# Turning the row maxima with a DMA transpose instead of TensorE and ScalarE, in an attention and feed-forward kernel

**Trace summary.** The page is one execution under the profiler, slowest core; times in us unless marked ns, Lnnn a source line. Parts: engine busy times, 40 slices in busy tenths (PEclk is TensorE's granted clock), DMA queues, the critical chain, the costliest instruction groups (busy, mean ns, idle before and its releaser), DMA issues.

```text
span 1393.7 us, 32314 instructions
## 1 busy us (share of the span) xinstructions
PE 1358.3 (97%) x12616; PEld 398.1 (29%) x12616; DVE 1299.4 (93%) x1285; ACT 1210.5 (87%) x2414; POOL 781.2 (56%) x1048
## 2 busy tenths in 40 slices
PE   8899999999999999999999999999999999999997
PEld 6122222222222222222222222222222222222223
DVE  6989999999999999999999999999999999999945
ACT  3278999899998999998998999989999999999993
POOL 5632473757647475655745576474756547363343
PEclk9589999999999999999999999999999999999999
DMA  5223041611334131431316213251323413121111
GB/s 159 69 48 77 20 91 31 155 44 54 89 70 110 36 105 40 108 97 35 76 43 150 52 53 90 56 117 44 91 48 84 91 40 75 45 84 38 48 33 46
DMA packets 133323, 99.06 MB, mean 71 GB/s; under 512 B 78548, under 2 KB 119380, under 8 KB 131732
## 3 DMA queue, kind: packets, MB, share of 16 engines
q1 hardware_dynamic: 133028, 96.87, 28.3%
q10 hardware_dynamic: 144, 0.13, 0.0%
HBM read 46.01 MB, written 24.63 MB: 51 GB/s over the span
## 4 chain that ended last, share of the span: by engine, by line
PE 79%; DVE 9%; ACT 7%; issue 2%; POOL 2%; DMA 1%; SPq 1%; DVEq 0%; ACTq 0%; POOLq 0%
PE pv L1260 34%; PE smax L1238 32%; DVE row_max L1670 6%; ACT probs L1099 5%; PE ring L1494 3%; PE ring L1288 3%; PE ring L1458 3%; PE ring L1501 2%; ACT heads L1167 1%; PE ring L1440 1%; PE ring L1472 1%; ACT rot_in L1076 1%; DMA alpha_sb<-in_L_ffn_alpha 0%; DMA q_rows<-max_rows 0%; DMA inv_rows<-inv_sums_dram 0%
## 5 line engine op out<-in xcount | busy, mean ns | idle before, releaser
L1670 DVE TENSOR_REDUCE row_max<-smax 128x1 f32<-128x1024 f32 x1024 | 1188.5, 1215 | 48.3 <-PE smax L1238 43.6
L1099 ACT ACTIVATE probs<-ring 128x512 f32<-128x512 f32 x2048 | 1101.1, 598 | 96.1 <-PE ring L1288 72.8
L1288 PE MATMUL ring<-q_rows,k_rows 50*128 50x512 f16 x2048 | 639.4, 384 | 2.0 <-DMA q_rows<-max_rows 1.9
L1238 PE MATMUL smax<-k_rows,q_rows 48*128 48x512 f16 x2048 | 629.9, 388 | 9.1 <-DVE row_max L1670 6.9
L1260 PE MATMUL pv<-probs,v_cols 128*32 128x256 f32 (+1 forms) x7096 | 626.0, 425 | 6.1 <-ACT heads L1167 6.1
L1238 PEld LDWEIGHTS smax<-k_rows,q_rows 48*128 48x128 f16 x2048 | 114.8, 94 | 472.4 <-DVE row_max L1670 258.2
L1260 PEld LDWEIGHTS pv<-probs,v_cols 128*32 128x32 f32 x7096 | 139.8, 108 | 346.6 <-issue 191.7
L1288 PEld LDWEIGHTS ring<-q_rows,k_rows 50*128 50x128 f16 x2048 | 131.7, 93 | 53.5 <-ACT probs L1099 46.5
L645 POOL TENSOR_TENSOR attnT<-pairs,inv_rows 128x512 f32<-128x512 f32 x31 | 39.6, 1276 | 189.5 <-DMA inv_rows<-inv_sums_dram 189.5
L984 POOL TENSOR_SCALAR row_unit<-row_max 128x16 f32<-128x16 f32 x64 | 16.8, 262 | 148.8 <-ACT max_parts L1111 148.6
L331 POOL TENSOR_SCALAR sf_nm<-sf_bn 128x4 f32<-128x4 f32 x15 | 3.4, 228 | 88.3 <-DVE sf_bn L1665 88.3
(11 more groups left out here) (216 smaller groups left out, 996.3 us busy)
## 6 DMA issues: line engine op xcount, KB each, us to landing
q_stage_dram<-q_parts SPq DMA_DIRECT2D x48, 256.0 KB, 2.6
q_rows<-q_stage_dram SPq DMA_DIRECT2D x30, 384.0 KB, 5.4
res<-in_L_attn_x SPq DMA_DIRECT2D x16, 512.0 KB, 4.2
pairs<-heads SPq DMA_DIRECT2D x63, 128.0 KB
inv_rows<-inv_sums_dram SPq DMA_DIRECT2D x31, 256.0 KB
out<-res SPq DMA_DIRECT2D x15, 512.0 KB, 3.9
x_in<-in_L_attn_x SPq DMA_DIRECT2D x7, 1024.0 KB, 6.8
k_rows<-k_stage_dram SPq DMA_DIRECT2D x62, 96.0 KB, 3.3
```

Of the source, the lines that this page charges most:

```text
L1099: eng.activation(probs[:, s % PSLOTS, j, :], ring[:, (h.base + n) % RING, :], ACT.Exp, scale=score_unit).then_inc(ring_read, 1)
L1238: mm = eng.matmul(smax[:, side, c, :], q_rows[at:to, qc, kv * KVP + jp, qt * P:(qt + 1) * P], k_rows[at:to, kv, c * 512:(c + 1) * 512], st ...
L1288: eng.matmul(ring[:, (h.base + n) % RING, :], k_rows[at:to, g, kt * P:(kt + 1) * P], q_rows[at:to, h.qc, g * KVP + j // 2, :], start=True, ...
L1670: eng.tensor_reduce(row_max[:, g % 2, at:at + 1], smax[:, side, :, :].rearrange("p c n -> p (c n)"), AX.X, ALU.max).then_inc(max_read, 1)
```

**Old kernel.**

| | before |
|---|---|
| median of three runs | 1392.54 us |
| profiled execution, its own time | 1395.69 us |
| its span | 1393.7 us |
| TensorE matmuls (PE) busy | 1358.3 us, 97% |
| VectorE (DVE) busy | 1299.4 us, 93% |
| ScalarE (ACT) busy | 1210.5 us, 87% |
| GpSimd (POOL) busy | 781.2 us, 56% |
| chain that ended last | PE 79%, DVE 9%, ACT 7% |

**Task.**

```python
q = x @ Wq; k = x @ Wk; v = x @ Wv        # k, v repeated 4 times over the heads
q = _rope(q, cos, sin); k = _rope(k, cosk, sink)
scores = jnp.einsum('bhqd,bhkd->bhqk', q, k) / jnp.sqrt(jnp.float32(D))
p = jax.nn.softmax(scores, axis=-1)
o = jnp.einsum('bhqk,bhkd->bhqd', p, v)
# ... attention returns o @ Wo; the layer:
x = x + _layernorm(attn(_layernorm(x)))
x = x + _layernorm(ffn(_layernorm(x)))    # ffn: ternary weight * alpha, plus bias
```

**Patch.** The parts of the maxima are no longer turned on TensorE and copied out by ScalarE (the job MT, at the end of every step with s % 8 = 5). SyncE's queue issues a DMA transpose of 128 columns, which hold the 32 of the parts and zeros, waits until it has landed, and then issues the two row moves as before; the place of this in the queue's program is step s % 8 = 4. The spread of the inverse sums that stood at step 4 stands at step 5, behind them.

```diff
-TURN = (-LEAD) % KT + 1
+TURN = (-LEAD) % KT
-INVERT, SPREAD, SCALED = {22: 0, 4: -1}, {22: 0, 4: -1}, {25: 0, 7: -1}
+INVERT, SPREAD, SCALED = {22: 0, 4: -1}, {22: 0, 5: -1}, {25: 0, 7: -1}
...
-        out = [("MT", s // KT)] if self.turns(s) else []
+        out = []
...
-        max_parts = sb("max_parts", [P, 2, 2, MROWS, KVP * ST], F16)
-        max_rows = sb("max_rows", [MROWS * G * ST, 2, P], F16)
+        max_cols = sb("max_cols", [P, 2, P], F16)
+        max_parts = max_cols[:, :, 0:MROWS * G * ST].rearrange("p a (r m n) -> p a r m n", r=2, m=MROWS)
+        max_rows = sb("max_rows", [P, 2, P], F16)
...
                         qc, g = nxt // HKV % 2, nxt % HKV
-                        eng.wait_ge(ring_read, h.done("MT", s // KT))
+                        nth = h.group0 + s // KT + 1
+                        at_least(eng, max_loaded, (nth - 1) * 32)
+                        eng.wait_ge(max_split, (nth + 1) * 2)
+                        eng.dma_start_transpose(max_rows[:, nxt % 2:nxt % 2 + 1, :], max_cols[:, nxt % 2, :]).then_inc(max_turned, 16)
+                        eng.wait_ge(max_turned, (nth + 1) * 16)
...
+            eng.memset(max_cols[:, :, :], 0.0).then_inc(consts, 1)
...
-                if h.scores:
-                    eng.wait_ge(ring_full, h.done("MT", g - 3) if g >= 3 else h.base)
+                at_least(eng, max_turned, (nth - 1) * 16)
...
-                    if kind == "MT":
-                        par = (a[0] + 1) % 2
-
-                        at_least(eng, max_loaded, (h.group0 + a[0]) * 32)
-                        move(max_rows[:, par, :], src[0:MROWS * G * ST, 0:P // 2].bitcast(F16))
-                    elif kind == "XT":
+                    if kind == "XT":
...
-                    if kind == "MT":
-                        nth = h.group0 + a[0] + 1
-                        par = (a[0] + 1) % 2
-                        eng.wait_ge(max_split, (nth + 1) * 2)
-                        mm = eng.transpose(dst[0:MROWS * G * ST, 0:P // 2].bitcast(F16),
-                                           max_parts[:, par, :, :, :].rearrange("p r m n -> p (r m n)"),
-                                           ident_h[:, :])
-                    elif kind == "XT":
+                    if kind == "XT":
```

More of the change, by code:

```diff
@@ L219, in jobs_behind @@
     def jobs_behind(self, s, i):
[L221 to L225, removed]
+        return self.jobs(s) if i == (1 if self.scores else 3) else []
     def ring_free(self, n):
@@ L383, in sandwich_kernel @@
         max_scaled = sem("max_scaled")
+        max_turned = sem("max_turned")
         max_loaded = sem("max_loaded")
@@ L1774 @@
 RAISED = 1
-CONSTS = 8
+CONSTS = 9
 CONSTS_FIRST = 6
```

**Effect.** New time over old: 1.0543, so slower.

The changed kernel takes 1470.22 us in the median of four runs (1464.52 to 1471.45), beside 1393.17 us for the kernel before on the same chip: a ratio of 1.0543, with a 95% interval of 1.0526 to 1.056. It is 77 us slower. The profiled execution has a span of 1462.4 us, against 1393.7 us before.

The account below looks back on a forecast made before the run. The prediction took TensorE (97% busy) and VectorE (93%) as the bound. It summed 1392.5 - 9 + 27 = 1410 us, less some 8 us of catching up, to 1402 us, range 1383 to 1412.

Parts of the forecast that it names:

- the price of the held projection: First output projection in 15 groups overlapping an epilogue: TensorE held 1.8 us each by late inverse sums, 27 us added.
- The gain of 9 us: 64 transposes off TensorE: 12 us expected, without about 3 us swallowed by the wait in the 15 epilogue groups.
- the 8 us to be caught up: Some 8 us taken off: VectorE and ScalarE catch up in the new waits, and the spread may land faster.
- The main term of the forecast: DMA queue in 15 groups: transpose wait and row moves delay the spread, and the projection without slack, 27 us.
- The shift: Spread of the inverse sums on the DMA queue: issued at 735.9 instead of 734.09, 1.8 us later.
- The 12 us of gain: TensorE: 64 transposes of 220 ns removed, 14.1 us, of which 12 us shows because VectorE can follow.
- The other side: Transpose lands in about 1 us or spread lands quicker: projection not held, 1381 us; over 0.2% faster given 0.30.

**Why the prediction was right in its direction and wrong in its size.**

**The cause.** The kernel became 77 us slower because the spread of the inverse sums now leaves late. The DMA queue stands until the DMA transpose of the maxima has landed and moves the rows before it spreads; GpSimd's scaling of the heads comes later by as much; and the first output projection of each of 15 halves holds TensorE for 2.9 to 3.7 us, 48.8 us in all. On top of it the granted clock of TensorE falls to half around each wait, which cost another 23 to 25 us. With the spread issued between the DMA transpose and the wait for it, and nothing else changed, the kernel took 1404.58 us instead of 1470.22. With only the order of spread and row moves changed in the kernel before, and no DMA transpose at all, it took 1433.71 us instead of 1393.44.

**The step that failed** is the price of the held projection. The forecast added 15 times 1.8 us, 27 us, for it and nothing for the clock, where the waits measured 48.8 us and the clock 23 to 25. The gain of 9 us and the 8 us to be caught up, which it took off, did not show in the sum.

**The mechanism was foreseen.** The main term of the forecast was that the projection had no slack and that the spread would come late, and the runs bear it out. In the kernel before the projection started 0.10 us behind its operand in 6 of the 15 halves and 0.2 to 0.45 us behind it in the others. The DMA transpose was put at 2.2 us to landing and took 2.3 in the median.

**The shift was taken from one half that was not typical.** The forecast read the spread 2.13 us behind the store of the inverse sums in the kernel before, and put the delay at 1.8 us. In 12 of the 15 halves it had stood 1.48 to 1.51 us behind it. In the changed kernel it stands 4.22 to 4.24 us behind in 10 of them and later in the others, where the forecast's sum gave 3.94. The typical delay is 2.7 us, and the spread itself then lands some 0.4 us later rather than earlier, as had been hoped (GpSimd starts 4.0 to 4.4 us after its issue, against mostly 3.6 to 3.9). So the term was 15 times 3.2 us and not 15 times 1.8. Of the 1.4 us between them some 0.6 come from the half that was read, 0.3 from the queue and 0.4 from the landing. The same half misled the forecast on the rows of the maxima: it had them go out 0.3 us sooner, but counted from ScalarE's read of the finished group at step 2 they go out 0.6 us later than before in the typical half (10.66 us behind it instead of 10.08, or 12.01 instead of 11.44).

**The clock was left out.** This is the step that is missing in the sum. The granted clock fell to half, 1.2 GHz, once around each of the 15 waits, for 3.4 us in 11 of them and for 6.8 us in four. In 10 halves the first projection's six matmuls took 1.44 us instead of 0.83. In the five others, where the clock fell while they ran or behind them, they took 0.81 to 1.32 us. With 13 matmuls of no use put into each wait, the projection began no sooner, its clock stayed up, and the kernel took 1445.62 us instead of 1470.22: 24.6 us, or 1.6 us for each of the 15 waits. In the two profiled executions the intervals with the wait shrank by 23.1 us. The Trainium skill, "TensorE: Matmul & The Clock Gate", section "Why this matters for your kernels", advises against idle gaps between bursts of matmuls, since the clock then drops to 4/8; the trace here agrees: in the half at 684 to 690 us the clock's mean is 1.00 before the end of the wait and 0.52 in the last two microseconds.

**The 12 us of gain did not come.** It was reckoned that nearly all of the 14.1 us of transposes would show, since VectorE's idle time of 43.6 us was larger. But that is a sum over the run, and much of it lies elsewhere. Each half of 32 steps can be cut into four intervals, by the moments at which ScalarE reads a finished head group. Steps 2 to 10, with the first projection, lost 67.9 us in 15 halves. Of the others, steps 10 to 18 gave back 3.9 us in 16 halves, but 2.9 of them in the first one, which in the trace of the kernel before held a stretch at half clock (0.50 from 98 to 104 us, against 1.00 in the changed kernel). Of the 15 left, nine gave back 0.25 us each, as the 220 ns of a transpose would have it, and six changed by -0.1 to +0.6; with the spread issued ahead of the wait, all 15 gave back 0.25. Steps 18 to 26, where VectorE and TensorE are level, gave nothing, and steps 26 to 2 lost 1.8 us, with 0.2 us gained in about half of them and up to 1.3 us lost in others. There VectorE's means and variances of the feed-forward output wait longer for GpSimd (29.6 us in all, against 22.3), whose scaling of the other pair waits for its spread; that link was read from the traces and not tried. In two kernels that took each maximum over 896 of the 1,024 keys, which made VectorE's reduction 127 ns shorter, the intervals of steps 18 to 26 did shorten by 0.2 to 0.4 us in 12 of 16 cases when the transpose left TensorE.

**Nothing was caught up.** The 8 us that the forecast took off, since VectorE and ScalarE would catch up in the waits, did not appear. In the profiled executions, 48.8 us of waits and 23.1 us of clock, less the 15 transposes that left the interval with the wait (15 times 0.22 is 3.3 us), make 68.6 us, where that interval lost 67.9. With the 1.4 us less in the other intervals the sum is 67 us, and the two profiled spans differ by 68.7. The medians differ by 77, since the profiled execution of the changed kernel, 1464.52 us, was the fastest of its four, 5.7 us below their median, and that of the kernel before, 1395.69 us, lay 2.5 us above its own. The clock's term is a difference between two kernels, so this sum is good to a few microseconds only.

**The other side was no real one.** The forecast's other case, 1381 us if the projection is not held, fails even with the wait removed. When the spread went first, TensorE waited for the rows of the maxima in its place (11.5 us of waits, against 1.9), and the kernel took 1404.58 us, 11 us more than before. Why these rows are late was read from the traces and not tried: they go out 0.6 us later than before, and behind the spread. In the kernel before, the copy through TensorE and ScalarE had gone on while the queue was busy with the spread; a DMA transpose stands in that same queue.

**What to carry to other kernels.**

Work moved from a compute engine to a DMA joins the queue's order: before moving it, list what else that queue issues in the same stretch, and who waits for each. A wait for a landing in the queue's program delays all that stands behind it (here the wait and the row moves held the spread back by 2.7 us), so issue whatever is ready between the issue and the wait. The Trainium skill, "DMA: Bandwidth & Descriptors", section "Rules for kernel authors", says to issue a DMA early and wait on its semaphore late; here putting the spread between the transpose and the wait for it took the kernel from 1470.22 to 1404.58 us.

Read a slack in all of its repetitions, not in one, and price a new wait on TensorE with the lower clock that comes with it, here some 1.6 us beside a wait of 3.2 us. Compare traces interval by interval, and look at the granted clock where one interval stands out: a stretch at half clock in one trace alone looked like 2.9 us of gain. A gain on an engine that is level with another one shows only where that engine alone sets the pace.

**What the runs showed of the hardware.**

A wait of TensorE near 2 us may or may not go with a halved clock. With the spread moved behind the rows in the kernel before, the clock fell at or behind 11 of 15 waits of 1.6 to 2.3 us. One of 2.01 us was followed by two microseconds at 0.50, and one of 2.09 us by a clock of 1.00 throughout. The cost of such a wait was 3.1 us in the first case and 1.6 us in the second. So equal waits can differ by a factor of two in what they cost.

A DMA transpose of 128 by 128 float16 values, a 32 KB tile, took 2.3 us from issue to landing in the median (2.3 to 4.1), 1.15 us of it in the queue. The transposes of act_parts, eight times as large, landed in 3.3 us in the kernel before, so the time to landing grew far less than the size.
